# Experts' results collected by nine tiles of 128 tokens, weighed as rows, with slots and weights moved by shift products

## The diff under test

The results are collected by nine tiles of 128 tokens (the last has 80) instead of twelve of 92. `dispatch` and the router still have slots and weights by tiles of 92, one token per partition; 0/1 shift matrices move both to the wide tiles, by float32 matmuls on TensorE that stand in `run_blocks` ahead of the loop, and VectorE copies the results from PSUM. In `combine` VectorE multiplies each gathered tile by its weight, one scalar per partition, and adds up the four; TensorE turns the sum once (two transposes per tile), and VectorE adds it to `m.h`. The turning of the ternary weights is spread over fewer tiles, two groups per tile.

```diff
-    m.pair_idx = nc.alloc_sbuf_tensor("pair_idx", [ROWT, 4 * NROWT], I32)[:, :]
+    m.pair_idx = nc.alloc_sbuf_tensor("pair_idx", [P, 4 * NWIDE_T], I32)[:, :]
+    m.pair_weight = m.small[:, 200:200 + 4 * NWIDE_T]
...
+            shifts = shift_matrix(m)
+            nc.gpsimd.memset(shifts, 0.0).then_inc(shifts_cleared, 1)
+            pool.wait_ge(shifts_cleared, 1)
+            nc.gpsimd.tensor_copy(shifts[:, P - 1:P - 1 + ROWT], m.ident[0:ROWT, 0:ROWT])
...
-            link(nc.vector.tensor_copy(pair_idx, pair_slot))
...
+def to_wide_tiles(nc, m):
+
+    shifts, g_all = shift_matrix(m), 2 * NROWT
+    slots = slots_by_route(m).rearrange("p (i t g) -> p i t g", i=2, g=2)
+    weights = m.small[0:ROWT, 0:64].rearrange("p (i n) -> p i n", i=2)[:, :, 0:g_all].rearrange(
+        "p i (t g) -> p i t g", g=2)
+    for bank, of in ((6, slots), (7, weights)):
+        for wide in range(NWIDE_T):
+            n = token_rows(wide)
+            tiles = range(wide * P // ROWT, (wide * P + n - 1) // ROWT + 1)
+            for t in tiles:
+                at = P - 1 - (t * ROWT - wide * P)
+                ins = nc.tensor.matmul(m.ps[0:n, bank * BANK + 4 * wide:bank * BANK + 4 * wide + 4], shifts[:, at:at + n],
+                                       of[:, :, t, :], start=t == tiles[0], stop=t == tiles[-1],
+                                       skip_group_check=True)
+    return ins
...
                     down(i, r)
+            to_wide_tiles(nc, m).then_inc(widened, 1)
             all_rounds(pe, step, 2)
...
             for r in range(ROUND):
                 set_index(0, r)
+            dve.wait_ge(widened, 1)
+            last = 4 * (NWIDE_T - 1)
+            for rows, cols in ((P, slice(0, last)), (token_rows(NWIDE_T - 1), slice(last, last + 4))):
+                nc.vector.tensor_copy(m.pair_idx[0:rows, cols], m.ps[0:rows, 6 * BANK:][:, cols])
+                nc.vector.tensor_copy(m.pair_weight[0:rows, cols], m.ps[0:rows, 7 * BANK:][:, cols])
...
-    got = [flat2[0:ROWT, i * D:(i + 1) * D] for i in range(ring)]
-    diag = [flat2[0:ROWT, ring * D + i * P:ring * D + i * P + ROWT] for i in range(8)]
-    weight = [m.small[0:ROWT, 32 * i:32 * i + g_all] for i in range(2)]
...
-            for n, (_, a) in enumerate(order):
+            for n in range(4 * NWIDE_T):
+                rows = token_rows(n // 4)
                 if n >= ring:
-                    pool.wait_ge(used, n - ring + 1)
-                pool.indirect_dma_start(got[n % ring], None, y_rows, bass.IndirectOffsetOnAxis(
-                    ap=pair_idx[:, a:a + 1], axis=0)).then_inc(m.fetched[n % ring], 16)
+                    pool.wait_ge(weighed, n - ring + 1)
+                pool.indirect_dma_start(got[n % ring][0:rows, :], None, y_rows, bass.IndirectOffsetOnAxis(
+                    ap=pair_idx[0:rows, n:n + 1], axis=0)).then_inc(m.fetched[n % ring], 16)
...
-            def diagonal(n):
-                a = order[n][1]
-                if n >= 8:
-                    dve.wait_ge(used, n - 7)
-                nc.vector.tensor_scalar(diag[n % 8], m.ident[0:ROWT, 0:ROWT],
-                                        weight[a // g_all][:, a % g_all:a % g_all + 1], None,
-                                        ALU.mult).then_inc(diag_ready, 1)
+            chain = linker(dve, weighed)
+
+            def weigh(t):
+                rows = token_rows(t)
+                out = total[t % 2][0:rows, :]
+                for q in range(4):
+                    n = 4 * t + q
+                    row, by = got[n % ring][0:rows, :], m.pair_weight[0:rows, n:n + 1]
+                    dve.wait_ge(m.fetched[n % ring], 16 * (n // ring + 1))
+                    if q == 0:
+                        chain(nc.vector.tensor_scalar(out, row, by, None, ALU.mult))
+                    else:
+                        chain(nc.vector.scalar_tensor_tensor(out=out, in0=row, scalar=by, in1=out, op0=ALU.mult,
+                                                             op1=ALU.add))
+
+            def add_sum(t):
+                o, n = t * P, token_rows(t)
+                dve.wait_ge(sum_turned, t + 1)
+                out = m.h[:, :, o:o + n]
+                nc.vector.tensor_tensor(out, out, m.ps[:, (t % 2) * BANK:(t % 2) * BANK + KD * n].rearrange(
+                    "p (k n) -> p k n", k=KD), ALU.add).then_inc(sum_taken, 1)
...
+                elif t < 6:
+                    take_up(2 * t - 8)
+                    take_up(2 * t - 7)
                 elif t < 8:
-                    take_up(t - 4)
-                else:
-                    take_down(t - 8)
+                    take_down(2 * t - 12)
+                    take_down(2 * t - 11)
...
-            for n in range(4):
-                diagonal(n)
             row_scales(1)
-            for t in range(NROWT):
-                if t + 1 < NROWT:
-                    for n in range(4 * t + 4, 4 * t + 8):
-                        diagonal(n)
-                dve.wait_ge(used, 4 * (t + 1))
-                out = m.h[:, :, t * ROWT:(t + 1) * ROWT]
-                nc.vector.tensor_tensor(out, out, m.ps[:, (t % 2) * BANK:(t % 2) * BANK + KD * ROWT].rearrange(
-                    "p (k n) -> p k n", k=KD), ALU.add).then_inc(sum_taken, 1)
+            for t in range(NWIDE_T):
+                weigh(t)
+                if t:
+                    add_sum(t - 1)
                 weights_beside(t)
+            add_sum(NWIDE_T - 1)
...
+            def turn_sum(t):
+                n = token_rows(t)
+                pe.wait_ge(weighed, 4 * (t + 1))
+                if t >= 2:
+                    pe.wait_ge(sum_taken, t - 1)
+                for k in range(KD):
+                    to = (t % 2) * BANK + k * n
+                    ins = nc.tensor.transpose(m.ps[:, to:to + n], total[t % 2][0:n, k * P:(k + 1) * P],
+                                              m.ident[0:n, 0:n])
+                ins.then_inc(sum_turned, 1)
...
-                if 3 <= t < 7:
-                    turn_up(t - 3)
-                elif 7 <= t < 11:
-                    turn_down(t - 7)
+                if 3 <= t < 5:
+                    turn_up(2 * t - 6)
+                    turn_up(2 * t - 5)
+                elif 5 <= t < 7:
+                    turn_down(2 * t - 10)
+                    turn_down(2 * t - 9)
...
-            for t in range(NROWT):
-                if t >= 2:
-                    pe.wait_ge(sum_taken, t - 1)
-                for q in range(4):
-                    n = 4 * t + q
-                    pe.wait_ge(m.fetched[n % ring], 16 * (n // ring + 1))
-                    pe.wait_ge(diag_ready, n + 1)
-                    for k in range(KD):
-                        to = (t % 2) * BANK + k * ROWT
-                        ins = nc.tensor.matmul(m.ps[:, to:to + ROWT], got[n % ring][:, k * P:(k + 1) * P],
-                                               diag[n % 8], start=q == 0 and k == 0, stop=q == 3,
-                                               skip_group_check=True)
-                    ins.then_inc(used, 1)
+            for t in range(NWIDE_T):
+                turn_sum(t)
```

More of the change, by code:

```diff
@@ L55 @@
 NROWT = N // ROWT
+NWIDE_T = -(-N // P)
 MAX_BLOCKS = 98
@@ L1366, in dispatch @@
     counts, n_blocks, ends, starts, hits = (flat1[:, 4700 + 64 * i:4764 + 64 * i] for i in range(5))
-    pair_slot, pair_block, pair_place = (flat1[0:ROWT, 5100 + 48 * i:5148 + 48 * i] for i in range(3))
+    pair_slot = slots_by_route(m)
+    pair_block, pair_place = (flat1[0:ROWT, 5148 + 48 * i:5196 + 48 * i] for i in range(2))
     expert_col = flat1[:, 5300:5301]
@@ L1378, in dispatch @@
     with stage(nc, "both_ready", "sums_ready", "step", "hot_ready", "hot_used",
-               "experts_ready", "experts_turned", "rows_turned", "rows_taken", "rows_stored") as (
+               "experts_ready", "experts_turned", "rows_turned", "rows_taken", "rows_stored", "shifts_cleared") as (
             block, both_ready, sums_ready, step, hot_ready, hot_used, experts_ready,
-            experts_turned, rows_turned, rows_taken, rows_stored):
+            experts_turned, rows_turned, rows_taken, rows_stored, shifts_cleared):
         @block.tensor
@@ L1478, in dispatch, with token_rows, slots_by_route, shift_matrix @@
     return x_rows, y_rows, pair_idx, slot_token, block_expert, rounds
+def token_rows(t):
+    return min(P, N - t * P)
+def slots_by_route(m):
+    return m.s2[0:ROWT, 0, 0:4 * NROWT]
+def shift_matrix(m):
+    return m.s1[0:ROWT, 0, 0:2 * P + ROWT]
+def to_wide_tiles(nc, m):
[13 more added lines that the diff above has]
+    return ins
 def slot_rows(m):
@@ L1527, in run_blocks @@
                "stored_0", "stored_1", "stored_2", "stored_3",
-               "index_ready", "idled", "rows_turned", "xt_ready", "gate_ready", "silu_ready", "hidden_ready", "down_ready",
+               "widened", "index_ready", "idled", "rows_turned", "xt_ready", "gate_ready", "silu_ready", "hidden_ready", "down_ready",
                "y_ready") as (
```

(21 more changed lines are left out.)

## What the kernel has to compute

```python
def _moe_group(x2, router_w, wg, wu, wd, top_k):      # called twice, top_k = 2, 32 experts each
    scores = softmax(x2 @ router_w)
    expert_weights, expert_indices = lax.top_k(scores, top_k)
    order = jnp.argsort(expert_indices.reshape(-1))
    ...
    gate = lax.ragged_dot(xs, wg, group_sizes)
    up = lax.ragged_dot(xs, wu, group_sizes)
    ys = lax.ragged_dot(silu(gate) * up, wd, group_sizes)
    ys = ys * flat_w[order][:, None]
    return jnp.zeros_like(x2).at[tok].add(ys)
h = h + moe(layernorm(h))
```

## Where the time went without the edit

| | us |
|---|---|
| median of 3 runs (1646.33 to 1663.31) | 1646.51 |
| the profiled execution | 1655.3 |
| its span | 1653.2 |
| TensorE busy | 1396.5 (84%) |
| VectorE busy | 820.4 (50%) |
| GpSimd busy | 562.9 (34%) |
| gathers of `combine`, from issue to landing, median | 3.9 |

### Profiler output for the unedited kernel

The page is one execution under the profiler, slowest core; times in us unless marked ns, Lnnn a source line. Parts: engine busy times, 40 slices in busy tenths (PEclk is TensorE's granted clock), DMA queues, the critical chain, the costliest instruction groups (busy, mean ns, idle before and its releaser), DMA issues. The chain is left out here.

```text
span 1653.2 us, 23851 instructions
## 1 busy us (share of the span) xinstructions
PE 1396.5 (84%) x8087; PEld 946.5 (57%) x8087; DVE 820.4 (50%) x2032; ACT 594.2 (36%) x1359; POOL 562.9 (34%) x677
## 2 busy tenths in 40 slices
PE   7998998777777774788858998999999987779998
PEld 4766675433333453777736767755666554446555
DVE  2223215679788848434434337930341349974222
ACT  2444246754546310133321113452234123333233
POOL 1000001279797900465648325500001037750000
PEclk9999999989999985799965597999979997988999
DMA  7111108000000020599932200020000200000000
GB/s 270 50 40 42 51 1 343 1 1 0 1 0 1 0 79 28 159 288 290 286 112 55 60 1 1 2 102 0 1 26 1 102 1 2 2 2 1 0 1 27
DMA packets 57655, 100.53 MB, mean 61 GB/s; under 512 B 13251, under 2 KB 35892, under 8 KB 55132
## 3 DMA queue, kind: packets, MB, share of 16 engines
q1 hardware_dynamic: 37212, 79.71, 14.1%
q0 software_dynamic: 9408, 9.65, 2.4%
q10 hardware_dynamic: 10944, 9.97, 1.7%
HBM read 78.81 MB, written 26.38 MB: 64 GB/s over the span
## 5 line engine op out<-in xcount | busy, mean ns | idle before, releaser
L187 PE MATMUL ps<-pick,ident_bf 128*128 128x512 bf16 x348 | 114.7, 401 | 48.8 <-POOL big L2173 20.7
L1159 POOL TENSOR_TENSOR s<-s,wa 128x690 f32<-128x690 f32 (+1 forms) x64 | 106.3, 1676 | 17.3 <-DVE s L1195 17.3
L1063 PE MATMUL ps<-s,ident 128*128 128x345 f32 (+1 forms) x256 | 97.3, 504 | 16.7 <-POOL s L1159 16.4
L1587 PE MATMUL ps<-big 128*128 128x128 f32 x616 | 87.1, 285 | 23.9 <-DMA big<-in_experts 16.5
L1587 PEld LDWEIGHTS ps<-big 128*128 128x128 f32 x616 | 76.3, 195 | 34.6 <-issue 22.4
L905 POOL TENSOR_TENSOR xn<-s 128x1104 f32<-128x1104 f32 x2 | 5.0, 2520 | 261.8 <-SPq L93 261.8
L1558 POOL DMA_INDIRECT big<-x_rows,block_idx x80 | 82.0, 1026 | 33.8 <-POOL idle L1557 24.4
L292 PE MATMUL ps<-big,wa 128*128 128x256 f32 (+1 forms) x352 | 86.0, 405 | 0.6 <-ACT s L233 0.6
L187 PEld LDWEIGHTS ps<-pick,ident_bf 128*128 128x128 bf16 x348 | 32.6, 102 | 83.7 <-issue 23.2
L411 ACT ACT_TABLE_LOAD x15 | 19.2, 1283 | 169.0 <-PEq L93 169.0
L1103 ACT ACTIVATE s<-big,small 128x340 f32<-128x340 f32 (+1 forms) x120 | 64.7, 590 | 37.4 <-DVE s L1195 24.0
(11 more groups left out here) (350 smaller groups left out, 3305.6 us busy)
## 6 DMA issues: line engine op xcount, KB each, us to landing
big<-in_experts SPq DMA_DIRECT2D x80, 256.0 KB
y_rows<-zeros SPq DMA_DIRECT2D x1, 13824.0 KB, 38.0
big<-in_experts SPq DMA_DIRECT2D x80, 128.0 KB
y_rows<-big ACTq DMA_DIRECT2D x76, 128.0 KB
wa<-in_w SPq DMA_DIRECT2D x8, 1024.0 KB, 5.0
wb<-in_pick SPq DMA_DIRECT2D x1, 2048.0 KB, 13.2
wa<-in_fc_q SPq DMA_DIRECT2D x2, 1024.0 KB, 5.9
wb<-in_mw SPq DMA_DIRECT2D x1, 2048.0 KB, 9.2
```

The lines of the kernel that those rows point to most:

```text
L187: nc.tensor.matmul(m.bank(bank), m.ident_bf[:, :], m.pick[:, 0:BANK], start=True, stop=True)
L1063: ins = nc.tensor.matmul(m.bank(Y, width[g]), m.ident[:, :], seen[s % 3][:, e * width[g]:(e + 1) * width[g]], start=False, stop=i == PAIRS ...
L1159: nc.gpsimd.tensor_tensor(both(seen[s % 3], width[g]), both(state[s % 3], width[g]), c_rows[:, 2 * i:2 * i + 2, 0:width[g]], ALU.mult).the ...
L1587: ins = nc.tensor.matmul(m.ps[:, to:to + P], w[r][:, half * D + k * P:half * D + (k + 1) * P], xt[r][:, k * P:(k + 1) * P], start=k == 0, ...
```

## Measured

| | before | after |
|---|---|---|
| median, us | 1649.42 (4 runs, 1646.33 to 1663.31) | 1633.18 (4 runs, 1628.83 to 1638.33) |
| span of the profiled execution, us | 1653.2 | 1636.5 |
| first gather of results to the next stage's matmuls, us | 88.5 | 64.1 |
| first turn of rows in the experts' loop, at us | 678.4 | 690.5 |

The account below looks back on a forecast made before the run. It took GpSimd's serial gathers, with TensorE busy in the second half, to set the collecting stage, and transfers to bound the experts' loop. 20.8 us less and 12.3 more saved 8.5: 1638 us, range 1626 to 1648.

Parts of the forecast that it names:

- 20.8 us less: Collecting of the experts' results: 36 gathers instead of 48 shorten it from 88.5 to 67.7 us.
- 12.3 us more: Ahead of the experts' loop: shift products end near 691, so the blocks start 12.3 us later than at 678.41.
- The shift products delay the loop by 12.3 us, and the loop can't catch up: Experts' loop: 80 weight loads take 17.7 us ahead of it; bound by transfers, it carries the delay to the end.
- A gather's issue does not grow with its rows: 35 steps of 1.48 us: Collecting stage, GpSimd: gathers of 128 rows keep the 1.48 us step of 92 rows, for 35 steps.
- The feared case: Collecting stage: issue grows with rows to 1.64 us, 16.6 us more over 36 gathers, giving 1655 us; no separate chance given.
- 8.9 us lost to longer gathers, and 7 us behind the last one: Collecting stage: 8.9 us lost as before, some 7 us for the last tile's landing, weighing, turn and addition.
- VectorE's weighing costs as much as the diagonals did and hides behind the gathers: Collecting stage, VectorE: diagonals are exchanged for about as much weighing, hidden behind the gathers.
- TensorE is busy all the time in the second half at the half clock, and the change takes this off: Collecting stage's second half: TensorE busy 25.00 of 25.00 us at 0.50; the change takes 96 weighing matmuls off it.

## Looking back

### Why the prediction was right in its direction and the gain was mis-sized

The kernel got faster by 16.2 us between the medians (ratio 0.9886, interval 0.9849 to 0.9923). In the traces, collecting the experts' results takes 64.1 us instead of 88.5, and the experts' loop ahead of it starts 12.1 us later, behind the shift products (small matmuls that move slots and weights to the wide tiles, 17 us). The main cause of the gain is that the results are collected by nine tiles of 128 tokens instead of twelve of 92. This relieves both things that bounded the stage. GpSimd issues 36 gathers one after the other instead of 48, which took 54.6 us from the first to the last instead of 78.5; and weighing nine tiles on TensorE takes 144 records instead of 192, even before VectorE takes the weighing over. With these tiles, but the weighing put back on TensorE, the stage took 64.6 and 67.1 us in two runs. TensorE's clock rose before the end of both; at the half clock throughout it would have been some 74 us, an estimate from the 6.7 us that one of them ran at the full clock. So moving the weighing to VectorE brought 0.5 to 3.0 us as measured, and some 10 us by that estimate. Without the wide tiles it would have brought little: in the kernel before, half of TensorE's weighing left out made the stage 3.0 us shorter, as the 48 gathers still took 78.9 us. Half of the gain was paid back by the shift products.

The prediction was a difference of two terms, 20.8 us less and 12.3 us more, so 1638 us; 1633.18 us was measured, inside its range of 1626 to 1648. It gave a change within 1% a chance of 0.72 and more than 1% faster 0.22; 1.1% was measured, with an interval on both sides of 1%.

- *The shift products delay the loop by 12.3 us, and the loop can't catch up.* Right. 80 weight loads took 17 us (17.7 forecast), the first block's rows were turned 12.1 us later and the collecting stage began 11.4 us later. With the products moved behind the loop it began 9.8 us earlier again and the span fell by 10.0 us. The loop works at a DMA share of 0.90. Its transfers wait for used-up weights, so TensorE's late start delays them too: while the second half of the products ran, from 682.0 to 690.5, the DMA share was 0.12.
- *A gather's issue does not grow with its rows: 35 steps of 1.48 us.* This is the term that was mis-sized. The issue didn't stay the same but got shorter, 0.96 us at 128 rows against 1.18 at 92, a step of 1.26, which is 35 x 0.22 = 7.7 us more gain. A row for it was there: a gather of 128 rows elsewhere took 1.03 us, and it was read only as "no growth". The feared case, growth with the rows to 1.64 us, is refuted. That 92 is the odd number, and not 128 the good one, is shown by the kernel before with 96 rows per gather: 0.91 us each, and landing after 2.6 us instead of 3.9. The trace agrees in that 92 rows land later and 96 and 128 alike (3.9 us against 2.6 and 2.7), but no view here shows the number of engines that a gather used, so the reason for the dearer issue stays open.
- *8.9 us lost to longer gathers, and 7 us behind the last one.* Both too small: 10.5 and 9.6 us. In the tail VectorE's copy of the turned ternary weights stands ahead of the weighing of the seventh tile. TensorE turns these weights from the fourth tile on, in the time of four tiles instead of eight; VectorE waited 5.1 us for the last of the first half of them, and weighed the last three tiles only then. These two misses, 1.6 and 2.6 us, took back part of the 7.7 us above: that the 24.4 us measured lie only 3.6 us from the 20.8 forecast is in part luck.
- *VectorE's weighing costs as much as the diagonals did and hides behind the gathers.* The cost was too small: 16.4 us (9 operations of 0.37 us and 27 of 0.48) against 11.1. It was hidden but for the tail.
- *TensorE is busy all the time in the second half at the half clock, and the change takes this off.* True of the kernel before, but the change takes it off only in part: from 905 to 915 TensorE was still busy 10.00 of 10.00 us at 0.50, with the turned weights. Nor did the prediction say how near the two bounds were. In the kernel before, faster gathers alone (96 rows) gave 5.6 us, half the weighing left out gave 3.0, and both together 17.1. So shorter gathers alone gained little; that the wide tiles gained much with the weighing still on TensorE fits the quarter of the weighing that they take away, but the clock rose in the same two runs, and no run separates the two.

By the traces the sum is 24.4 less and 11.4 more (the later start of the collecting stage), 13.0 us. The rest between that and the 16.2 us of the medians is within the interval; the unchanged stages behind took between 706 and 715 us in the traces of this study.

### What to carry to other kernels

Where one engine issues gathers one after the other, count the gathers and the time from one start to the next, and try a row count of a full tile; here a step that fetches 28% fewer rows (92 for 128) wasn't cheaper but dearer (1.48 us against 1.26). Before crediting a relieved engine, look for a second bound close by: two bounds a few us apart show little gain for either alone and a large one for both. Small preparatory matmuls cost their weight loads (0.21 us each here at a granted clock of 0.50, for four columns), so put them where TensorE waits anyway, not ahead of a loop that can't catch up.

### What the runs showed of the hardware

- A gather of 1 KB rows, issued on GpSimd: 92 rows 1.18 us and landed after 3.9, 96 rows 0.91 and 2.6, 128 rows 0.96 and 2.7. 92 rows were cut into 112 packets, the others into 48.
- Gathers take longer beside VectorE's large operations between SBUF tiles. In the kernel before, GpSimd's timeline, and then VectorE's:

```profile
859.97 3.61 POOL L1690 DMA_INDIRECT big<-y_rows,pair_idx  x1 [0.30 <-issue]
```

```profile
860.79 1.20 DVE L1732 TENSOR_SCALAR big<-big 128x2048 f32<-128x2048 f32 x1
862.03 1.23 DVE L1733 TENSOR_SCALAR big<-big 128x2048 f32<-128x2048 f32 x1
```

  The gather that takes 3.61 us ends at 863.58, just behind the second of them (863.26). The Trainium skill, SBUF — State Buffer, section "Who interferes with whom", says that a `tensor_scalar` can run in a mode that takes the port pair shared with GpSimd, which then waits; the trace agrees. In the changed kernel two gathers took 3.00 and 2.02 us beside two `tensor_tensor` of 128x2048 (2.28 and 2.29 us), but three beside the `tensor_reduce` of 128x2048 (2.29 and 2.23 us) took 0.96 to 0.98, so size alone isn't it. All gathers of a stage together took 8 to 11 us more than their median, in every kernel of this study; no run took VectorE's operations away, so how much of it is theirs is not shown.
- TensorE was busy 35.00 of 35.00 us from 890 to 925 in the kernel before and granted 0.50 all the while, and still until 942. With wide tiles weighed on it, as densely, it was granted 1.00 from about 915 in one run and from about 923 in the other. The clock of a dense stretch couldn't be told beforehand.
